# A new order of all work on TensorE, written as tables of words, in an attention kernel

**Profile.** How to read it: one execution, slowest core, us unless ns; L and a number is a source line. 1 busy time by engine, 2 the same in 40 slices (tenths; PEclk the granted TensorE clock), 3 DMA queues, 4 the chain that set the end, 5 groups by cost and what they waited for, 6 DMA issues and landing times.

```text
span 286.8 us, 4339 instructions
## 1 busy us (share of the span) xinstructions
PE 266.9 (93%) x1579; PEld 128.1 (45%) x1579; DVE 193.1 (67%) x219; ACT 176.3 (61%) x214; POOL 177.4 (62%) x162
## 2 busy tenths in 40 slices
PE   8999979989799999999999999999999788899963
PEld 7447533334344444445444544455444333362422
DVE  6377867776776767776777677766877688763223
ACT  3334357666777676766587686755677767656760
POOL 4993999999999999994030599991000899600000
PEclk9999999999999999999999999999999999999999
DMA  6813411521710020146600000335500001011002
GB/s 220 255 74 115 180 41 56 186 93 32 263 41 0 5 71 3 61 185 215 231 9 2 1 2 1 127 143 204 154 0 3 1 5 37 1 36 41 0 2 73
DMA packets 16309, 22.73 MB, mean 79 GB/s; under 512 B 2392, under 2 KB 8408, under 8 KB 16288
## 3 DMA queue, kind: packets, MB, share of 16 engines
q1 hardware_dynamic: 15456, 21.77, 22.0%
q10 hardware_dynamic: 832, 0.69, 0.8%
HBM read 8.41 MB, written 2.11 MB: 37 GB/s over the span
## 4 chain that ended last, share of the span: by engine, by line
PE 78%; DVE 16%; issue 3%; ACT 1%; DMA 1%; POOL 0%; DVEq 0%; ACTq 0%; POOLq 0%
PE o_ps L1036 19%; PE job_ps L811 15%; PE pair_ps L1008 14%; DVE maxima L676 13%; PE pair_ps L1021 11%; PE job_ps L925 4%; PE job_ps L823 2%; PE pair_ps L811 2%; PE pair_ps L1043 2%; PE o_ps L823 1%; PE pair_ps L899 1%; PE job_ps L866 1%; DVE qk L692 1%; PE job_ps L883 1%; PE job_ps L873 1%
## 5 line engine op out<-in xcount | busy, mean ns | idle before, releaser
L676 DVE TENSOR_REDUCE maxima<-pair_ps 128x2 f32<-128x1024 f32 x128 | 155.5, 1222 | 58.6 <-PE pair_ps L1008 58.4
L520 ACT ACTIVATE probs<-pair_ps 128x1024 f32<-128x1024 f32 x128 | 130.7, 1025 | 59.9 <-PE pair_ps L1021 59.2
L1036 PE MATMUL o_ps<-probs,vals 128*32 128x512 f32 x512 | 68.2, 605 | 0.8 <-ACT probs L520 0.8
L1021 PE MATMUL pair_ps<-stack 64*128 64x512 f32 x256 | 56.3, 438 | 8.7 <-DVE maxima L676 7.0
L1008 PE MATMUL pair_ps<-stack 63*128 63x512 f32 x256 | 63.3, 491 | 0.3 <-DVE stack L683 0.3
L1008 PEld LDWEIGHTS pair_ps<-stack 63*128 63x128 f32 x256 | 23.9, 183 | 48.3 <-issue 39.6
L391 POOL TENSOR_TENSOR vals<-v_new,row 128x256 f32<-128x256 f32 x16 | 11.4, 733 | 40.2 <-ACT v_new L561 39.9
L1021 PEld LDWEIGHTS pair_ps<-stack 64*128 64x128 f32 x256 | 24.1, 184 | 26.6 <-DVE maxima L676 18.9
L493 POOL TENSOR_TENSOR prod<-amap,x_tok 128x1024 f32<-128x1024 f32 x12 | 28.6, 2385 | 0.4
L366 POOL TENSOR_TENSOR x_lo<-x_raw,x_hi 128x1024 fp32r<-128x1024 f32 x3 | 7.2, 2384 | 20.8 <-ACT x_hi L526 20.8
L1036 PEld LDWEIGHTS o_ps<-probs,vals 128*32 128x32 f32 x512 | 10.1, 108 | 20.9 <-issue 18.0
(11 more groups left out here) (139 smaller groups left out, 304.8 us busy)
## 6 DMA issues: line engine op xcount, KB each, us to landing
stack<-qk SPq DMA_DIRECT2D x90, 128.0 KB, 2.1
x_tok<-x SPq DMA_DIRECT2D x4, 512.0 KB, 3.8
out<-y SPq DMA_DIRECT2D x8, 256.0 KB, 2.2
x_raw<-xT SPq DMA_DIRECT2D x3, 512.0 KB, 5.0
fa_now<-fa_rows SPq DMA_DIRECT2D x4, 256.0 KB, 4.2
row<-rows SPq DMA_DIRECT2D x1, 544.0 KB, 5.9
x_raw<-xT ACTq DMA_DIRECT2D x1, 512.0 KB, 5.0
qk<-wdirT SPq DMA_DIRECT2D x2, 256.0 KB, 3.6
```

The costliest lines, as they stand in the source:

```text
L520: nc.scalar.activation(probs[:, t % 4, :, :], ps[:, :, :], ACT.Exp, scale=SCALE).then_inc(exp_done, 1)
L676: nc.vector.tensor_reduce(maxima[:, gg % 2, :, pair, i], pair_ps[SLOT["S", u]][:, :, :], AX_X, ALU.max, negate=True).then_inc(s_reduced, 1)
L1021: ins = nc.tensor.matmul(pair_ps[SLOT["T", t]][:, a, :], stack[64 * a:64 * a + ROWS + 1, 1, p, j * P:(j + 1) * P], stack[64 * a:64 * a + R ...
L1036: ins = nc.tensor.matmul(o_ps[h * VW:(h + 1) * VW, :], vals[:, j, gg % G * HG + h, :], probs[:, (2 * k + h // 2) % 4, h % 2, :], start=(j ...
```

**Timings so far.**

| what | value |
|---|---|
| time, median of three (lowest to highest) | 289.14 us (288.78 to 289.9) |
| the profiled execution, its time and its span | 288.7 us, 286.8 us |
| TensorE (PE) busy | 266.9 us, 93% |
| VectorE (DVE) busy | 193.1 us, 67%; of it maxima 155.5 us in 128, 1222 ns each |
| ScalarE (ACT) busy | 176.3 us, 61%; of it exponentials 130.7 us in 128, 1025 ns each |
| GpSimd (POOL) busy | 177.4 us, 62% |
| chain that ended last | PE 78%, DVE 16%, issue 3% |
| of the chain, maxima (L676) | 13% |
| granted TensorE clock | 1.0 of full speed over the span |

**Task.**

```python
qkv = (x @ Wqkv.T + bqkv).reshape(Bb, Ss, 3, H, HD).transpose(2, 0, 3, 1, 4)
q, k, v = (qkv[0], qkv[1], qkv[2])
attn = jax.nn.softmax(jnp.einsum('bhid,bhjd->bhij', q, k) / jnp.sqrt(jnp.float32(HD)), axis=-1)
coh = jax.nn.sigmoid(jnp.tanh(comb @ Wc1.T + bc1) @ Wc2.T + bc2).transpose(0, 2, 1)
mod = attn * coh[..., None]
mod = mod / (mod.sum(-1, keepdims=True) + 1e-08)
...
fa = jax.nn.softmax(jnp.einsum('be,se->bs', fp, pe), axis=-1)
mod = (1.0 - fi) * mod + fi * fa[:, None, :, None]
out = jnp.einsum('bhij,bhjd->bhid', mod, v).transpose(0, 2, 1, 3).reshape(Bb, Ss, Ee)
return out @ Wout.T + bout
...
x = x + _L0_cond_ref(...)
x = x + _L1_cond_ref(...)
```

**Change tried.** The step tables, the fixed distance of 12 between S and T, and the rule for W are replaced by three tables of words, for the first, the two middle and the last batch. All engines walk the one list made from them. A word is S, T, W, a job (with + for the next batch and - for the batch before), xh (ScalarE's rounding of x) or fore (the first half of the last output product). On VectorE q, k and out jobs are evacuated after the next S's reduction, as before after the next step's. The slot numbers still go round in the order of the S and T events. No instruction's work is altered. The diff, cut to its core:

```diff
-LEAD = 12
-JOB_STEPS = {"max0": 9, "max1": 17, "max2": 25, "max3": 33, "coh0": 2, "coh1": 6, "z": 7, "v1": 10, "zt": 11,
-             "q0": -20, "k0": -18, "q1": -14, "k1": -10, "v0": -6, "field": 27,
-             "tok0": 24, "tok1": 32, "tok2": 40, "tok3": 48, "back0": 36, "back1": 52, "out0": 60, "out1": 62}
-FIRST_STEPS = {"k0": 0, "dq1": 1, "dk1": 2, "q1": 3, "k1": 4, "v0": 5, "v1": 6, "cond": 7, "norms": 7, "coh0": 8,
-               "max0": 9, "fpre": 9, "coh1": 10, "z": 11, "zt": 13, "fpair": 16, "flog": 20}
-LAST_STEPS = {"tok3": 46, "back1": 47, "out0": 48, "out1": 49}
-EARLY = 15
-FORE_STEP = 38
+FIRST = (
+    "S k0 S S dq1 S dk1 v0 q1 S xh+ S cond k1 v1 S S coh0 coh1 norms S S max0 fpre q0+ S k0+ T S T z T S W fpair "
+    "S T S q1+ S T T W S T max1 S S S k1+ T S W T S T W T S T W T S T field S T S max2 W zt T T S flog W T S T tok0 "
+    "W S T S v0+ S T S W")
+MIDDLE = (
+    "T S W max3- S T S v1 T S S coh0 T S W S T T tok1- W T S T back0- W S xh+ T S max0 W T S coh1 S T T tok2- W T "
+    "S S q0+ W z T T S k0+ T S T W zt S max1 T S tok3- W W S T S q1+ S T S v0+ T S T back1- W S T T W tok0 T S S "
+    "W max2 T S k1+ T T S out0- S T S W W field T S T out1- S T W")
+LAST = (
+    "S T S W T tok1- T S W max3- S T S v1 S T S W S T coh0 T S T W tok2- T S T W max0 S T S coh1 S T S W T S W S "
+    "T T tok3- T S W z S S T W T back0- S T S max1 W back1- T S S out0- T S T W S T S max2 W zt T S T tok0 T W T "
+    "S T W T S W S T T out1- S T T W S T W max3 T T tok1 W T field T W T T back0 W T T W T tok2 T W W tok3 fore "
+    "back1 out0 out1")
+def items():
+    table, count = [], {"S": 0, "T": 0, "W": 0}
+    for b, line in enumerate([FIRST] + [MIDDLE] * (B - 2) + [LAST]):
+        for word in line.split():
+            if word in count:
+                table.append((word, count[word]))
+                count[word] += 1
+            else:
+                table.append((word.rstrip("+-"), b + word.count("+") - word.count("-")))
     return table
...
+EVENTS = [item for item in ITEMS if item[0] in ("S", "T")]
+LEAD = EVENTS.index(("T", 0))
...
@@ the vector engine's order
-            for n in range(LAST_STEP + 2):
-                if n < STEPS:
+            held = [("q0", 0)]
+            for name, n in ITEMS:
+                if name == "S":
                     reduce_scores(n)
...
+                    for job in held:
                         evacuate(job)
+                    held = []
...
+                elif name in LATE and ITEMS.index((name, n)) < ITEMS.index(("S", STEPS - 1)):
+                    held.append((name, n))
+                elif name not in NOT_JOBS:
+                    evacuate((name, n))
@@ TensorE's order
-            for n in range(LAST_STEP + 1):
-                if n < STEPS:
+            for name, n in ITEMS:
+                if name == "S":
                     scores_for_max(n)
-                if LEAD <= n < STEPS + LEAD:
-                    scores(n - LEAD)
-                k = weigh_at(n)
-                if k is not None:
-                    weigh_values(k)
-                if n == PER_BATCH * (B - 1) + FORE_STEP:
+                elif name == "T":
+                    scores(n)
+                elif name == "W":
+                    weigh_values(n)
+                elif name == "fore":
                     output_fore()
-                for job in JOBS.get(n, []):
-                    run_job(job)
+                elif name not in NOT_JOBS:
+                    run_job((name, n))
```

More of the change, by code:

```diff
@@ L44 @@
-LAST_STEPS = {"tok3": 46, "back1": 47, "out0": 48, "out1": 49}
-BEFORE = ["dq0", "dk0", "q0"]
-EARLY = 15
-FORE_STEP = 38
 POOL_SPLIT = 2
 LATE = ("q0", "q1", "k0", "k1", "out0", "out1")
[L56 to L63, removed]
-    return table
@@ L67 @@
-JOBS = jobs_by_step()
-LAST_STEP = max(JOBS)
-ORDER = [(name, 0) for name in BEFORE] + [job for n in range(LAST_STEP + 1) for job in JOBS.get(n, [])]
+BEFORE = ["dq0", "dk0", "q0"]
+FIRST = (
[3 rows of a table added]
+MIDDLE = (
[3 rows of a table added]
+LAST = (
[4 rows of a table added]
+def items():
[7 more added lines that the diff above has]
+                table.append((word.rstrip("+-"), b + word.count("+") - word.count("-")))
+    return table
@@ L70 @@
+ITEMS = items()
+NOT_JOBS = ("S", "T", "W", "xh", "fore")
+ORDER = [(name, 0) for name in BEFORE] + [item for item in ITEMS if item[0] not in NOT_JOBS]
 PLACE = {job: n for n, job in enumerate(ORDER)}
[L73 to L81, removed]
-        if n < STEPS:
[L83 to L86, removed]
@@ L89 @@
-EVENTS = events()
-ALONE = len(EVENTS) - LEAD
+EARLY = len(BEFORE) + len([item for item in ITEMS[:ITEMS.index(("T", 0))] if item[0] not in NOT_JOBS])
+EVENTS = [item for item in ITEMS if item[0] in ("S", "T")]
+LEAD = EVENTS.index(("T", 0))
+ALONE = EVENTS.index(("S", STEPS - 1)) + 1
 SLOT = {event: n % 2 if n < LEAD else (n - LEAD + 2) % 3 if n < ALONE else
@@ L108, in last_early, with last_use_of_x @@
     return ORDER[max(n for n in range(EARLY) if n % 4 == bank)]
+def last_use_of_x(b):
+    return max(((name, b) for name in ("k1", "v1", "coh1")), key=PLACE.get)
 ROW_BV, ROW_BOUT, ROW_Q, ROW_GATE, ROW_END = 0, 256, 512, 1024, 1088
@@ L524, in x_high @@
                 if b >= 2:
-                    wait_job(act, ("v1", b - 2))
+                    wait_job(act, last_use_of_x(b - 2))
                 nc.scalar.activation(x_hi[:, b % 2], x_raw[:, :, :], ACT.Copy).then_inc(x_hi_done, 1)
@@ L657, in _ @@
                 evacuate((name, 0))
-            for n in range(LAST_STEP + 1):
-                if n % PER_BATCH == 4 and n // PER_BATCH < B - 1:
-                    x_high(n // PER_BATCH + 1)
-                if LEAD <= n < STEPS + LEAD:
-                    exponentials(n - LEAD)
-                k = weigh_at(n)
-                if k is not None and k % IT == IT - 1 and k // IT != G * B - 2:
-                    attention_out(k // IT)
-                for job in JOBS.get(n, []):
-                    evacuate(job)
+            for name, n in ITEMS:
+                if name == "T":
+                    exponentials(n)
+                elif name == "W":
+                    if n % IT == IT - 1 and n // IT != G * B - 2:
+                        attention_out(n // IT)
+                elif name == "xh":
+                    x_high(n)
+                elif name not in NOT_JOBS:
+                    evacuate((name, n))
         @block.vector
@@ L787, in _ @@
                 direct_low((name, 0))
-            for n in range(LAST_STEP + 2):
-                if n < STEPS:
+            held = [("q0", 0)]
+            for name, n in ITEMS:
+                if name == "S":
                     reduce_scores(n)
[L791 to L797, removed]
-                        evacuate(job)
-                for job in JOBS.get(n, []):
-                    if job[0] not in LATE:
-                        evacuate(job)
+                    for job in held:
+                        evacuate(job)
+                    held = []
+                elif name == "W":
+                    if n == IT * (G * B - 1) - 1:
+                        attention_out(n // IT)
+                elif name in LATE and ITEMS.index((name, n)) < ITEMS.index(("S", STEPS - 1)):
+                    held.append((name, n))
+                elif name not in NOT_JOBS:
+                    evacuate((name, n))
         @block.tensor
```

**Forecast.** TensorE was taken to set the pace, VectorE close behind. Up to 8 us from entries and 4 us from waits made up to 12; with burst waits against it, about 10 us off gave 279 us, range 270 to 287.5 us.

**After the run.** Run time went down by 8.2%.

| | before | new order |
|---|---|---|
| median of four runs (lowest to highest) | 289.52 us (288.78 to 291.64) | 267.41 us (264.32 to 269.05) |
| ratio to before, 95% interval | | 0.918 (0.913 to 0.924) |
| profiled execution, time and span | 288.7 us, 286.8 us | 269.05 us, 266.9 us |
| mean granted TensorE clock in the profiled run | 1.00 | 0.98 |
| last reduction of an S starts, and from there to the end | 259.1 us, 27.7 us | 243.5 us, 23.4 us |

The last row is counted in the two programs. Behind the last S the old list still has 13 T and 8 W, the new one 11 T and 7 W, so part of the shorter end is work that now stands earlier. The four runs of the new order differ in the granted clock: 1.00 in the one of 264.32 us, 0.985 to 0.987 in the ones near 267.4 us, 0.98 in the profiled one.

What follows compares the result with a forecast made beforehand.

Steps and rivals of the forecast that it cites:

- Two terms: On TensorE's path: fewer entries into runs, up to 8 us, and fewer waits for maxima, 4 us; together up to 12.
- The term of the waits: From 225 to 250 us: seven periods lose some 6 us waiting for maxima; jobs moved between them save 4 us.
- Entries into runs of score pairs: On TensorE: 128 runs of two take 85.8 us, 85 runs of three 77.4 us; up to 8 us off.
- The start and the tail hardly shorten: At both ends of the kernel: loads and the final chain hold them, so little time is gained there.
- Against the gain: At the score slots: three fill in one burst, leaving VectorE 2.5 us of reduction that the next run may wait for.
- the rival: Each second run waits some 0.3 us longer for a reduction; 43 waits take 13 us back, about 292 us; slower 0.09.

Runs made afterwards that it cites:

- the five-buffer one: The new order with the moved GpSimd operation, with five buffers for the exponentials instead of four: 261.52 us, 0.901 of before.

**Why the prediction missed the time.**

The prediction said faster, 279 us within 270 to 287.5 us. It was faster, but 267.4 us lies below the range. The gain was 22.1 us where about 10 us were forecast. (S and T are the two copies of each score tile, a pair of matmuls each; W weighs the values with the exponentials of T; a run is a stretch of S and T with no W and no job in it.) The main cause of the gain is that TensorE no longer waits for VectorE's reductions to maxima: with these reductions halved in the old order the kernel fell from 289.9 to 275.9 us, by 14.0 us, while in the new order (with one late GpSimd operation moved, below) halving them gave only 1.05 us more. The difference, 13 us, is what the order removed of the part that halving can reach.

- **Two terms, fewer entries into runs of score pairs and fewer waits for maxima, with nothing computed less: right.** Both are there.
- **The term of the waits, put at 4 us, is the step that failed.** The prediction counted them only from 225 to 250 us, where TensorE's busy time visibly fell to 20.8 of 25 us, and took the 44.6 of 45 us before that as a full TensorE. For its own stretch the figure was good: with the reductions halved in the old order, 3.8 us came back between 225 us and the last reduction. But 10.7 us came back before 225 us. Of these 3.9 us lay before 77 us; TensorE was busy for only 34.8 of the 40 us from 40 to 80 us, which the prediction did not use. The other 6.8 us lay between 77 and 225 us, where TensorE counted as 99% busy. Measured, the waits were 13 to 14 us, three times the term. Of the 14.9 us by which that profiled span fell, 7.6 us had counted as TensorE's busy time. The chain that ended last had the sign of it: 13% of the whole span, 37 us, was maxima.
- **Entries into runs of score pairs, put at up to 8 us: about right, by two errors that cancel, which is luck.** The prediction took 128 runs of two and 85 of three at 0.19 us an entry, the 0.43 us of a first pair less the 0.24 us of a second. The programs have 131 and 103 runs, 28 entries fewer instead of 43. And one costs more: 27 more runs in the new order cost 6.8 us with cheap reductions, 0.25 us each with the exit from the run. 28 of them are 7 us.
- **The start and the tail hardly shorten: right for the first 38 us, half right for the tail.** The first T's exponential starts at 38.1 us before and 38.3 us after; by the first reduction of batch 1 the new order is already 6.9 us ahead (70.5 against 77.4 us). From the last S reduction to the end it was 27.7 us and is 23.4 us. Part of these 4.3 us is only moved: behind the last S stand 11 T and 7 W instead of 13 T and 8 W, about 1.5 us at 0.24 us a T and 1.0 us a W, against one small job more, 0.5 us. Three entries fewer, 0.75 us, are among the 28 above. In the old tail the chain also has two waits, 1.9 us for the reading of an out job behind the last reduction and 2.1 us for the load of max rows. The new tail has neither, but waits 3.8 us instead of 2.0 us for the last exponentials. That leaves an estimated 2 us as a gain of the tail itself; no experiment changed the tail alone.
- **Against the gain: a run of three needs all three slots free, so waits for reductions come back, some 2 us in the sum and up to 292 us as the rival. It did not happen here.** TensorE shows 0.6 us of waits for maxima in the new order, and halving them gave 1.05 us. But grouping has a danger of another kind. Holding jobs and W back in the old order until three pairs stood together gave 312.6 us. Most of the loss against 289.9 us, 16.2 of 22.7 us, was something the prediction had not seen (some of it perhaps low clock, 0.97 to 0.98 in that kernel): a W that is held back frees a buffer of the exponentials too late, ScalarE waits for it, the score slot stays full, and the next S waits. One buffer more took it to 296.4 us.
- **What came out against the new order was not forecast either.** TensorE got to the first W of batch 1 before GpSimd had made its values, stood still for 3.05 us, and the granted clock fell to 0.5 for about 10 us. One of four runs kept clock 1.0 and took 264.3 us; the others took 267.3 to 269.1 us. Moving that GpSimd operation up by two gives 261.8 us, 0.903 of before, the fastest version of this order together with the five-buffer one (261.5 us, no difference).

So, without the gap, the gain is 289.9 - 261.8 = 28.1 us: 13 for maxima, 7 for entries, about 2 in the tail. The remaining 6 us are not assigned to any part of the order. Some 1.4 us of them is clock: the kernel before took 288.5 us (median) in the five of its eleven runs that kept clock 1.0, while the new one with the moved operation kept it in all six runs (0.998 to 1.0). The shares were measured in different kernels and may overlap.

None of the parts that were tried alone gives the whole gain. With the new places but S and T strictly in turn the kernel took 285.1 us, and 272.6 us with a fifth buffer for the exponentials, so that this much of the gain doesn't need the free order of S and T. With the new places but the old order of jobs in them it took 312.9 us, and 293.7 us when max and tok jobs kept their new places. With the old order merely grouped it took 312.6 us, and 296.4 us with a fifth buffer. Where each job stands mattered most; which jobs carry it was not tried.

**What to carry to other kernels.**

When the chain of waits gives an engine 16% and the busy table says that the pacing engine is full, don't trust the busy table: halve that other engine's work in an experiment and read the price off. The share in the chain is a sign and no price: maxima were 37 us of it, and halving them gave 14 us. Size a wait over the whole span and not over the one stretch where it can be seen. Before work is reordered, list every ring (score slots, job bank, exponential buffers, max rows) and check for each which instruction frees it and which comes to need it; an order that is better for one ring can starve another, as the grouping alone did with 22.7 us. When the fast engine is made faster, look for the slow background engine whose results it now reaches first.

**What the runs showed of the hardware.**

- A pair of matmuls on the two halves of the array's rows takes 0.24 us in the chain behind another such pair and 0.43 us behind a full-array matmul or a W. By experiment one more run of such pairs costs 0.25 us, entry and exit together. This belongs beside the Trainium skill, TensorEngine Tiling, section Key Properties, which says that changing the tiling mode drains TensorE. By that rule every run of score pairs pays once at its entry; the trace agrees that it pays, and no run here shows that a drain is the reason.
- A standstill of TensorE of 3.05 us, between full activity on both sides, was followed by a granted clock of 0.5 (1.2 instead of 2.4 GHz) until about 109 us, and a W took 1.94 us instead of 1.0 us there. In the kernel with the old order of most jobs one of 1.77 us was followed by a clock of 0.5 too, from 142 to 144 us. The Trainium skill, TensorE: Matmul & The Clock Gate, Part 1, says that the throttled clock is the resting state and activity lifts it; the trace agrees. It doesn't happen each time: one run with the same order as the first, at 264.32 us, kept clock 1.0 all through.
- Durations of TensorE's matmuls can hold waits, and can hold the entry into a run. The same T matmul read 438 ns in the old order and 410 ns there with the reductions halved: waits. The same S matmul read 491 ns in both, and 442 ns in the new order, where S and T share the first place of a run: entries. With reductions halved in both orders, S and T together read 901 ns in the old and 878 ns in the new one; over 256 of each that is 5.9 us for 28 runs fewer, 0.21 us each.
